# A transformer layer on eight cores: pulling four K/V chunks per head pair earlier, and giving half of the last normalization to GpSimd

**Trace summary.** One profiled execution on the slowest core, in us unless ns is written; L12 is line 12 of the kernel. 1 busy time (PEld: TensorE's weight loads), 2 busy tenths in 40 slices (PEclk: granted clock), 3 DMA queues, 4 the chain that ended last, 5 costly groups with the idle time before them and its releaser, 6 DMA issues.

```text
span 4914.3 us, 37170 instructions; the slowest of 8 cores (4806.5 to 4914.3 us)
## 1 busy us (share of the span) xinstructions
PE 4281.6 (87%) x14312; PEld 2750.3 (56%) x14312; DVE 717.4 (15%) x1152; ACT 411.6 (8%) x723; POOL 29.1 (1%) x56
## 2 busy tenths in 40 slices
PE   6999799998999999999999999977999556888881
PEld 2444488776776777777677777743344233333330
DVE  0000000111111111111111111130000332111115
ACT  0000000111111111111111111130000000000000
POOL 0000000000000000000000000000000000000000
PEclk8888899999999999999999999998999877999995
DMA  3111223324214232232232142123111001000001
GB/s 112 45 47 49 90 77 117 96 73 124 86 61 143 87 115 78 79 121 74 96 123 86 60 144 85 55 82 117 49 51 42 15 22 34 26 26 26 26 17 68
DMA packets 332846, 359.57 MB, mean 73 GB/s; under 512 B 16896, under 2 KB 293504, under 8 KB 332416
## 3 DMA queue, kind: packets, MB, share of 16 engines
q1 hardware_dynamic: 325696, 332.02, 21.8%
q0 software_dynamic: 6976, 25.17, 1.3%
HBM read 331.97 MB, written 25.17 MB: 73 GB/s over the span
## 4 chain that ended last, share of the span: by engine, by line
PE 84%; DVE 6%; SPq 4%; DMA 3%; issue 2%; ACT 0%; DVEq 0%; POOL 0%; ACTq 0%; POOLq 0%
PE bank L338 18%; PE bank L362 17%; PE bank L247 11%; PE bank L898 9%; PE bank L627 9%; PE bank L455 5%; PE bank L403 5%; PE bank L412 5%; SPq L107 4%; DMA xb<-xT 1%; PE bank L817 1%; DMA qh<-q_hbm 1%; PE bank L913 1%; PE bank L942 1%; PE bank L955 1%
## 5 line engine op out<-in xcount | busy, mean ns | idle before, releaser
L338 PE MATMUL bank<-xb,wk 128*128 128x256 f32 x4096 | 923.1, 385 | 85.9 <-DMA xb<-xT 85.9
L338 PEld LDWEIGHTS bank<-xb,wk 128*128 128x128 f32 x4096 | 792.3, 194 | 227.5 <-issue 119.3
L362 PE MATMUL bank<-wv,xb 128*128 128x256 f32 x4096 | 903.8, 379 | 0.0
L362 PEld LDWEIGHTS bank<-wv,xb 128*128 128x128 f32 x4096 | 774.0, 190 | 114.8
L247 PE MATMUL bank<-xq,wqb 128*128 128x512 f32 x1024 | 520.3, 680 | 38.2 <-DMA wqb<-wqkv 38.2
L627 PE MATMUL bank<-yfm_all,wocol 128*128 128x512 f32 x1024 | 446.9, 594 | 40.6 <-DMA wocol<-wo 40.6
L898 PE MATMUL bank<-x1fm,wtcol 128*128 128x512 f32 x1024 | 450.9, 599 | 12.2 <-DMA wtcol<-wT 12.2
L247 PEld LDWEIGHTS bank<-xq,wqb 128*128 128x128 f32 x1024 | 221.8, 217 | 335.8 <-issue 335.8
L455 PE MATMUL bank<-qh,K 128*128 128x512 f32 (+3 forms) x768 | 306.4, 509 | 75.6 <-DMA qh<-q_hbm 62.1
L627 PEld LDWEIGHTS bank<-yfm_all,wocol 128*128 128x128 f32 x1024 | 195.3, 191 | 286.5 <-issue 286.5
L898 PEld LDWEIGHTS bank<-x1fm,wtcol 128*128 128x128 f32 x1024 | 198.5, 194 | 265.9 <-issue 265.9
(11 more groups left out here) (76 smaller groups left out, 931.9 us busy)
## 6 DMA issues: line engine op xcount, KB each, us to landing
xb<-xT SPq DMA_DIRECT2D x256, 512.0 KB, 6.8
wqb<-wqkv SPq DMA_DIRECT2D x64, 256.0 KB, 5.4
wk<-wqkv SPq DMA_DIRECT2D x32, 512.0 KB, 8.8
wv<-wqkv SPq DMA_DIRECT2D x32, 512.0 KB, 9.8
posb<-alibid SPq DMA_DIRECT2D x32, 512.0 KB, 9.0
wocol<-wo SPq DMA_DIRECT2D x64, 256.0 KB, 4.2
wtcol<-wT SPq DMA_DIRECT2D x64, 256.0 KB, 3.9
posb<-alibid SPq DMA_DIRECT2D x32, 448.0 KB, 3.4
```

Source lines behind the costliest of these rows:

```text
L338: mmk = p.op("tensor", (lambda bi_, fc_, oc_, tb_, par_: (lambda e: e.matmul(banks[bi_][:, 0:256], wk_sb[par_][:, fc_ * 256 + oc_ * 128: f ...
L362: mmk = p.op("tensor", (lambda bi_, fc_, tt_, tb_, par_: (lambda e: e.matmul(banks[bi_][:, 0:256], xb[tb_ % 2][:, fc_ * 256 + tt_ * 128: f ...
```

**Starting point.**

- three runs: 4873.19, 5258.0, 5663.57 us
- the profiled execution: 4915.82 us
- span of its slowest core (core 2); of all cores: 4914.3 us; 4806.5 to 4914.3 us
- TensorE matmul busy: 4281.6 us (87%)
- VectorE, ScalarE, GpSimd busy: 717.4, 411.6, 29.1 us
- mean granted clock of TensorE, core 2: 0.928 of full speed
- eight head pairs of attention: about 814 to 3304 us of the span
- application of the second layernorm: about 4835 to 4886 us of the span

**Computes.**

```
q, k, v = split(x @ W_qkv)
attn    = softmax(q k^T / sqrt(128) + alibi + causal mask)
x1      = layernorm(x + (attn v) @ W_o)
# FFN with a router: top 2 of 16 experts, each of rank 16
h       = silu(x1 @ rw1.T + rb1);  logits = (h @ rw2.T + rb2)[:, :16] + gates
coeff   = softmax over the two largest logits, 0 elsewhere
out     = x1 @ W.T + bias + sum_e coeff_e * (x1 @ A_e.T) @ B_e.T
result  = layernorm(x1 + out)
```

**Modification.** Two edits. In attention the first four key blocks of the first head of each pair take two generator steps instead of one, so that the 32 chunks are used up four key blocks earlier. In the last normalization the output columns with odd `oc` go to GpSimd instead of VectorE. The helper `Prog.op` lets GpSimd wait for its own preceding operation, as VectorE and ScalarE already do; operations that count by 16 (DMA) are left out of that.

```diff
     def op(self, eng, fn, sem=None, by=1):
-        if eng in ("vector", "scalar"):
+        if eng in ("vector", "scalar", "gpsimd") and by == 1:
             self.wait(eng, self.last_self.get(eng))
...
-            if eng in ("vector", "scalar"):
+            if eng in ("vector", "scalar", "gpsimd") and by == 1:
                 self.last_self[eng] = mk
...
                         if gen is not None:
                             next(gen, None)
+                            if hd2 == 0 and kc < 4:
+                                next(gen, None)
                         if prev is not None:
                             emit_pv(par, hd2, *prev)
...
                 for oc in range(FCN):
                     for tb in range(2):
-                        p.wait("vector", ln2mks[tb])
-                        p.op("vector", (lambda oc_, tb_: (lambda e: e.tensor_sub(
+                        eng = "vector" if oc % 2 == 0 else "gpsimd"
+                        sem = DV if eng == "vector" else GP
+                        p.wait(eng, ln2mks[tb])
+                        p.op(eng, (lambda oc_, tb_: (lambda e: e.tensor_sub(
...
-                        applymk = p.op("vector", (lambda oc_, tb_: (lambda e: e.tensor_mul(
+                        applymk[eng] = p.op(eng, (lambda oc_, tb_: (lambda e: e.tensor_mul(
...
-                        deps=[applymk])
+                        deps=[applymk["vector"], applymk["gpsimd"]])
```

More of the change, by code:

```diff
@@ L963, in build_program @@
                 ln2mks = emit_ln_fm((4, 5), (6, 7))
+                GP = "s_gp"
+                if GP not in sems:
+                    newsem(GP)
+                applymk = {"vector": None, "gpsimd": None}
                 for oc in range(FCN):
                     for tb in range(2):
-                        p.wait("vector", ln2mks[tb])
-                        p.op("vector", (lambda oc_, tb_: (lambda e: e.tensor_sub(
+                        eng = "vector" if oc % 2 == 0 else "gpsimd"
+                        sem = DV if eng == "vector" else GP
+                        p.wait(eng, ln2mks[tb])
+                        p.op(eng, (lambda oc_, tb_: (lambda e: e.tensor_sub(
                             x2fm[:, oc_ * 1024 + tb_ * 512: oc_ * 1024 + tb_ * 512 + 512],
                             x2fm[:, oc_ * 1024 + tb_ * 512: oc_ * 1024 + tb_ * 512 + 512],
-                            mbc[:, tb_ * 512:(tb_ + 1) * 512])))(oc, tb), DV)
-                        applymk = p.op("vector", (lambda oc_, tb_: (lambda e: e.tensor_mul(
+                            mbc[:, tb_ * 512:(tb_ + 1) * 512])))(oc, tb), sem)
+                        applymk[eng] = p.op(eng, (lambda oc_, tb_: (lambda e: e.tensor_mul(
                             x2fm[:, oc_ * 1024 + tb_ * 512: oc_ * 1024 + tb_ * 512 + 512],
                             x2fm[:, oc_ * 1024 + tb_ * 512: oc_ * 1024 + tb_ * 512 + 512],
-                            rbc[:, tb_ * 512:(tb_ + 1) * 512])))(oc, tb), DV)
+                            rbc[:, tb_ * 512:(tb_ + 1) * 512])))(oc, tb), sem)
                 out_mks = []
```

**Effect.** Run time went up by 2.3%.

| | before | after |
|---|---|---|
| undisturbed runs | 4867.23 to 4893.66 us | 4950.91 to 5006.54 us |
| ratio of those runs | 1 | 1.0228, 95% interval 1.0175 to 1.0281 |
| profiled execution | 4915.82 us | 4967.69 us |
| span of its slowest core | 4914.3 us (core 2) | 4966.2 us (core 0) |
| span of core 5 | 4806.5 us | 4913.0 us |

The kernel became slower by 2.3%; the interval reaches from 1.75 to 2.81%, so whether the loss is past 2% stays open.

A forecast was written before the change was run, and what follows sets the result against it. The prediction took TensorE as the limit in attention, with K/V chunks as its filler. Its terms 57 + 14 - 10 added about 60 us to 4873 to 4916 us, giving 4960 us, between 4890 and 5035.

The forecast's parts named there:

- The mechanism: Pair boundaries in attention: key blocks 12 to 15 run bare, next pair's loads stay behind alibi loads, first chunk waits longer.
- the head start of the loads: Pair boundaries: time from load issue to first scores falls from 16.5 to 7 us at most; 57 us over six boundaries.
- The bare ends: Last key blocks of each pair, without chunks: an estimated 2 us each, 14 us over seven pairs.
- The gain at the end: Last normalization: GpSimd's 32 operations at 1.2 us take about 38 us against 51 now, saving 10 us.
- their disturbing each other: Last normalization: VectorE and GpSimd slow each other, some 25 us at the end; part of the slower case.
- the case for a slower kernel: Boundaries and last normalization: qh waits plus engines slowing each other give 5030 us; chance of slower than within 2%: 0.21.
- scores at the boundaries waiting some 5 us for qh: Pair boundaries: score matmuls also wait for qh, some 5 us at seven boundaries; part of the slower case.
- The sum: Whole kernel: 57 + 14 - 10, about 60 us more, giving 4960 us, 1.2% slower and within 2%.
- the doubled blocks in front: Front of each pair: no wait seen there that the doubled chunks would fill, so little comes back.

**Why the prediction was wrong, and in what it was right.**

**The main cause of the loss is the load queue at the pair boundary.** With the last four key blocks bare, that is, without a K/V chunk between their matmuls, TensorE reaches the next pair early, but SyncE issues that pair's 8.5 MB (qh, wk, wv, two x blocks) in order behind the alibi loads of those blocks. On core 5 the six boundary waits for x rose from 42.1 to 120.1 us, and attention from 2465.4 to 2559.7 us. With the same doubled blocks but chunks until the end of the pair, the kernel was at 1.004 of before, with 49.0 us of x waits; with the weights of the pair loaded earlier, attention was back at 2467 to 2489 us, with 34.6 us. Both undo the wait by different means, and both undo the loss in attention.

**The mechanism was predicted; the size of its term was too small.** The prediction said that the head start of the loads, the time from their issue to the next pair's first scores, would fall from 16.5 to 7 us "at most", and so cost 9.5 us at each of six boundaries, 57 us. This term is the step that failed: 78.0 us were measured, 13 at a boundary. The prediction read the 7 us from the last pair, between the scores of key block 13 and the end, and took that bound as the value. But the queue is released later, by VectorE's add of key block 13, which frees the buffer of the last alibi load; it follows the scores and a copy on ScalarE, and the loads went 2.2 us behind the scores. Measured after the change, the head start was 5.4 us on core 0 and 1060.94 - 1056.82 = 4.1 us on core 5, where it had been 16.5 at the same boundary. That is 12.4 us lost there, close to the 78.0 / 6 = 13 us that a boundary cost. That the loads would need the same time was right: from issue to first chunk 26.4 us before and 26.9 after on core 5, and 30.6 and 30.4 on the two slowest cores.

**The bare ends cost less than estimated.** They were put at 14 us; the waits for the exp grew by 5.8 us on core 5. Another 9 us of the stage are longer busy time of TensorE for the same matmuls, whose cause was not followed.

**The gain at the end did not come.** The prediction let GpSimd take 1.2 us for an operation and VectorE keep its 692 ns, and so saved 10 us. At its start, beside VectorE operations that read PSUM, GpSimd did take 1.27 us, near the assumed 1.2. Together both took 1.5 us, one of each every 1.67 us, so that 32 pairs take about as long as 64 operations on VectorE alone: the stretch behind the last W matmul went from 112.9 to 115.2 us, and with the split undone it was 113.0. The smaller step that failed is to cost the two engines apart, 10 us saved where 2.3 were lost; the prediction named their disturbing each other only as part of the case for a slower kernel. Of that case the other part, scores at the boundaries waiting some 5 us for qh, did not come: on core 5 these waits were at most 0.7 us each.

**The sum.** 57 + 14 - 10, about 60 us, was forecast, on an assumed 4895 us, and so 1.2% and "within 2%". On core 5 it was 78 + 6 + 2 for x, exp and qh, 9 of longer busy time and 2 at the end, 97 us. Of the rest of the 106.5 us, about 12 lie between attention and the last W matmul, where the code is unchanged, and 2 were gained ahead of attention. The whole kernel's 2.3% lie at the 2% line, within an interval of 1.75 to 2.81%.

**What was right:** the doubled blocks in front filled no wait that was there. But waits there were, in the middle of the pairs, and the prediction did not see them: 55.2 us for qh, whose load stands behind an x load. They stayed (57.0), because four more chunks leave the x loads at the same key blocks. That nothing came back there was luck of the count: with two chunks pulled instead of four they fell to 2.1 us, and that kernel, with x waits as long (135.8 us), was only 0.7% slower than before. An account by the boundaries alone had forecast 1.8% for it; it had the boundary right and overlooked the middle.

**What to carry to other kernels.**

Filler for one engine is also time for the transfers that stand in order behind it: before moving filler, ask at each place it leaves which loads were hidden there and what releases them, and read the release from the instruction that frees the buffer, not from the nearest matmul. In an in-order load queue, a small urgent load behind a large one that waits for its buffer is as late as the large one; here a count of chunks alone decided some 55 us. Cost two engines that read the same memory together, not each by its own rate: here an operation of VectorE took 0.69 us alone and 1.51 beside GpSimd's.

**What the runs showed of the hardware that was not expected.**

VectorE and GpSimd went in step. GpSimd's first two operations ran beside the statistics of VectorE; from 4886 us on both applied the result. GpSimd in the kernel after (start us, us):

```profile
4871.15 1.27 POOL L975 TENSOR_TENSOR x2fm<-x2fm,mbc 128x512 f32<-128x512 f32 x1 [1536.83 <-DVE rbc L581]
4872.56 1.26 POOL L979 TENSOR_TENSOR x2fm<-x2fm,rbc 128x512 f32<-128x512 f32 x1
...
4887.90 1.52 POOL L979 TENSOR_TENSOR x2fm<-x2fm,rbc 128x512 f32<-128x512 f32 x1
4889.57 1.52 POOL L975 TENSOR_TENSOR x2fm<-x2fm,mbc 128x512 f32<-128x512 f32 x1
```

VectorE in the same stretch:

```profile
4872.70 1.67 DVE L558 TENSOR_TENSOR vt<-mbc 128x512 f32<-128x512 f32 x1
4874.48 0.69 DVE L561 TENSOR_TENSOR vt<-vt 128x512 f32<-128x512 f32 x1
...
4888.41 1.56 DVE L975 TENSOR_TENSOR x2fm<-x2fm,mbc 128x512 f32<-128x512 f32 x1
4890.08 1.56 DVE L979 TENSOR_TENSOR x2fm<-x2fm,rbc 128x512 f32<-128x512 f32 x1
```

The VectorE operation at 4872.70 became 1.67 us long while GpSimd worked beside it, and the next one, without GpSimd, took 0.69. In the common stretch each engine starts one operation every 1.67 us. The Trainium skill (SBUF — State Buffer, Who interferes with whom) says that a VectorE instruction with two inputs in SBUF contends with a GpSimd instruction that reads SBUF; the trace agrees, with 692 ns alone and 1508 together. The Trainium skill (SBUF — State Buffer, SBUF: two separate sides) also says that whichever of the two starts first gets the shared pair of ports for the whole instruction and that the other fully blocks; one after the other, 0.69 and 1.27 us would give a pair every 1.96 us or more, and the trace shows 1.67, so in this stretch one engine was not held for the whole recorded span of the other.

The same W matmuls took between 654.2 and 722.4 us on different cores and executions of these kernels, and a q stage ended between 477.0 and 557.9 us of the span (mean granted clock over the first 550 us 0.97 on core 5 of the execution before, 0.85 on its core 2). That is more than half of the effect under study, so stages were compared here, and not spans alone.
